# A transformer block with attention and routed experts: attention without loops, another output part, routing and scatters moved ahead of the weight splits

## What was changed

- POOL scatters first, and splits the weights of experts 0 to 3 behind the scatters; before, experts 0 to 2 were split ahead of them.
- ACT sends the zeros for the scattered rows at the start of the base tiles, and the four expert loads behind them.
- The routing's eight pieces run behind base tiles 0 to 4; the positions are known behind tile 3 (before: tile 6).
- Base tiles are transposed from where they lie; before, each was copied into `xt_in` by a DMA.
- Attention is written out as 32 units with constant waits; the stand-in units at both ends are gone.
- The output product is one fp32 product of `ct` and `wo`; before, three fp32r products of parts, made by ACT and POOL for every tile. All 16 context tiles have places of their own, eight are loaded during attention, residual rows have four places and not two, and the sums of the first two tiles are made during unit 30. The last unit is normalised behind output tile 2 (before: 4).

```diff
 # POOL
-            for e in range(RING - 1):
-                split(e)
             pool.wait_ge(s_zero, 16 * 4)
             pool.wait_ge(r_pos, 2)
             for t in range(NT):
                 for s in range(2):
                     pool.indirect_dma_start(xd, bass.IndirectOffsetOnAxis(ap=pos[:, s, t:t + 1], axis=0),
                                             xs[:, t, :], None).then_inc(s_disp, 16)
-            split(RING - 1)
+            for e in range(RING):
+                split(e)
 # DVE, between the base tiles
-            between = [route_rank, route_rank2, route_select, route_counts, route_tiles, route_slots, route_positions,
-                       route_experts]
+            between = [[route_rank, route_rank2], [route_select], [route_counts, route_tiles], [route_slots, route_positions],
+                       [route_experts]]
 # PE, x_T
-                    last = tr(bank[0][:, k * P:(k + 1) * P], xt_in[:, h, k * P:(k + 1) * P], ident)
+                    last = tr(bank[0][:, k * P:(k + 1) * P], (xs[:, n, :] if l is None else xt_in[:, h, :])[:, k * P:(k + 1) * P], ident)
 # attention, PE
-            weighted(None, -1, 7, True, False)
-            with pe.Fori(0, UNITS // UN) as it:
-                for lu in range(UN):
-                    for kt in range(8):
-                        scores(it, lu, kt)
-                        fill_pair(it, lu, kt)
+            for lu in range(UNITS):
+                for kt in range(8):
+                    scores(lu, kt)
+                    if lu + 2 < UNITS:
+                        fill_pair(lu + 2, kt)
...
 # output, PE
-                pe.wait_ge(o_lo, t + 1)
+                pe.wait_ge(o_ct[t], 16)
                 if t >= 2:
                     pe.wait_ge(o_done, t - 1)
                 for c in range(PAIRS):
-                    for j, (a, b) in enumerate([(ct_hi, wo_hi), (ct_hi, wo_lo), (ct_lo, wo_hi)]):
-                        last = mm(bank[h][:, 0:D], a[:, t % 4, c, :], b[:, c, :],
-                                  start=c == 0 and j == 0, stop=c == PAIRS - 1 and j == 2)
+                    last = mm(bank[h][:, 0:D], ct[t][:, c, :], wo[:, c, :], start=c == 0, stop=c == PAIRS - 1)
 # output, POOL
-            for t in range(NT):
-                pool.wait_ge(o_hi, t + 1)
-                nc.gpsimd.tensor_tensor(ct_lo[:, t % 4, :, :], ct[:, t % 4, :, :], ct_hi[:, t % 4, :, :].bitcast(F32),
-                                        ALU.subtract).then_inc(o_lo, 1)
 # DVE, unit UNITS - 2
+                if lu == UNITS - 2:
+                    route_weights()
+                    dve.wait_ge(s_bias, 16)
+                    rows_sum(0)
+                    rows_sum(1)
 # SP, in the units
+                if lu == UNITS // 2 + 2:
+                    for t in range(4):
+                        load_rows(t)
+                if UNITS // 2 + 3 <= lu < UNITS // 2 + 3 + TB:
+                    load_ctx(lu - UNITS // 2 - 3)
...
```

More of the change, by code:

```diff
@@ L116, in build @@
         KT = KT4[:, 0, :, :]
-        y_stage.append(KT_raw[:, 1, :, :].rearrange("p a b -> p (a b)"))
+        ct_at = [big[:, o:o + 8 * P] for o in (23552, 24576, 25600, 26624, 13312, 14336)]
+        ct_at += [KT_raw[:, 1, g, :] for g in range(2)] + [big[:, kt * 8 * P:(kt + 1) * 8 * P] for kt in range(8)]
+        ct = [a.rearrange("p (c q) -> p c q", c=8) for a in ct_at]
         QT_raw, QTs = sb_both("QT", [P, 4, QH])
@@ L224, in build @@
         t_cst = [sem(f"t_ctx_stored{i}") for i in range(2)]
[L225 to L228, removed]
         o_w = sem("o_w_in")
-        o_in = [sem(f"o_tile_in{i}") for i in range(2)]
-        o_ct = [sem(f"o_ctx_in{i}") for i in range(4)]
+        o_in = [sem(f"o_tile_in{i}") for i in range(4)]
+        o_ct = [sem(f"o_ctx_in{i}") for i in range(NT)]
         o_y = [sem(f"o_rows_picked{i}") for i in range(4)]
@@ L274, in base_part @@
             return raw[:, low], w[:, third], w[:, low]
-        fills = [[(lu, j) for j in range(16)] for lu in (-2, -1)]
+        fills = [[(v, j) for j in range(16)] for v in range(2)]
         items = PRO[:4] + fills[0] + PRO[4:] + fills[1]
@@ L313, in _, with load_x @@
                         sp.dma_start(kb[ds(row, P), :, :], stack[:, h, NH:NHK, :].rearrange("p (c e) k -> p c (e k)", e=2)).then_inc(a_qst[h], 16)
[L316 to L323, removed]
+            def load_x(n, h, first=False):
+                if not first:
+                    sp.wait_ge(f_xtp, n - 1)
                 k = n - NT
@@ L356, in move_xy, with load_q, load_k, load_v @@
                         store_y(n - 1, (n0 + h + 1) % 2)
[L358 to L364, removed]
+            for h in range(2):
+                load_x(NT + h, h, first=True)
+                store_y(NT - 3 + h, 1 - h)
+            move_xy(18, NT)
+            def load_q(v):
+                sp.dma_start(q_nat[:, v % 4, :, :], qd[v * QH:(v + 1) * QH, :].rearrange("(t p) c -> p t c", p=P)).then_inc(t_q[v % 4], 16)
+            def load_k(g):
                 for e in range(2):
                     sp.dma_start(k_nat[:, :, e * ST:(e + 1) * ST],
-                                 kd[ds(it * (UN // 8 * L) + g // 2 * L, L), g % 2 * ST:(g % 2 + 1) * ST].rearrange("(t p) c -> p t c", p=P)).then_inc(t_k, 16)
-            def load_v(it, g):
+                                 kd[g // 2 * L:(g // 2 + 1) * L, g % 2 * ST:(g % 2 + 1) * ST].rearrange("(t p) c -> p t c", p=P)).then_inc(t_k, 16)
+            def load_v(g):
                 sp.dma_start(v_nat[:, g % 2, :, :],
-                             vd[ds(it * (UN // 8 * L) + g // 2 * L, L), g % 2 * DV:(g % 2 + 1) * DV].rearrange("(t p) c -> p t c", p=P)).then_inc(t_v[g % 2], 16)
+                             vd[g // 2 * L:(g // 2 + 1) * L, g % 2 * DV:(g % 2 + 1) * DV].rearrange("(t p) c -> p t c", p=P)).then_inc(t_v[g % 2], 16)
             for h in range(2):
                 sp.wait_ge(a_qst[h], 16 + 48 * (NT // 2))
-            sp.wait_ge(s_tail, 16 * 3)
             sp.wait_ge(f_xtp, NT)
             for v in range(4):
-                load_q(v, v)
-            load_k(0, 0)
-            load_v(0, 0)
+                load_q(v)
+            load_k(0)
+            load_v(0)
             move_xy(NF - 2 - (NT + 18) - 1, NT + 18)
@@ L402, in load_max, with store_ctx, load_ctx, load_rows @@
                                  md[v % 2, e * QT:(e + 1) * QT, :].rearrange("(o t) p -> o (t p)", o=1)).then_inc(t_mx[v % 2], 16)
-            store_max(None, -2)
+            def store_ctx(u):
+                sp.wait_ge(t_nrm, u + 1)
+                sp.dma_start(cd[u * P:(u + 1) * P, :], ctx_nrm[:, u % 2, :]).then_inc(t_cst[u % 2], 16)
+            xo = x.rearrange("b (t p) d -> (b t) p d", p=P)
+            def load_ctx(t):
+                b, tb = divmod(t, TB)
+                half, q0 = divmod(tb, QT)
+                units = (b + 1) * UNITS // 2 - 1 + half
+                sp.wait_ge(t_cst[0], 16 + 16 * ((units + 1) // 2))
+                sp.wait_ge(t_cst[1], 16 + 16 * (units // 2))
+                if b:
+                    sp.wait_ge(t_pv, 8 * (UNITS - 1) + tb + 1)
+                    sp.wait_ge(t_add, 6 * (UNITS - 1) + ADDS[tb])
+                src = cd[P * b * 16:P * (b + 1) * 16, :].rearrange("(c s p) q -> s p c q", s=2, p=P)
+                sp.dma_start(ct[t], src[half, :, :, q0 * P:(q0 + 1) * P]).then_inc(o_ct[t], 16)
+            def load_rows(t):
+                if t >= 4:
+                    sp.wait_ge(o_done, t - 3)
+                sp.dma_start(fx[:, t % 4, :], xo[t]).then_inc(o_in[t % 4], 16)
+                sp.dma_start(fy[:, t % 4, :], yd[t * P:(t + 1) * P, :]).then_inc(o_in[t % 4], 16)
+            store_max(0)
             for n in (NF - 4, NF - 3, NF - 2, NF - 1):
@@ L408, in _ @@
                 sp.wait_ge(f_ys[h], YS_ALL[h])
-            load_max(None, -2)
-            store_max(None, -1)
+            load_max(0)
+            store_max(1)
             sp.dma_start(wo, w_out.rearrange("(c p) d -> p c d", p=P)).then_inc(o_w, 16)
[L412 to L431, removed]
@@ L453, in load_rows @@
-            def load_rows(t):
-                if t >= 2:
-                    sp.wait_ge(o_done, t - 1)
-                sp.dma_start(fx[:, t % 2, :], xo[t]).then_inc(o_in[t % 2], 16)
-                sp.dma_start(fy[:, t % 2, :], yd[t * P:(t + 1) * P, :]).then_inc(o_in[t % 2], 16)
-            for t in range(NT + 2):
-                if t < NT:
-                    load_ctx(t)
-                if t >= 2:
-                    load_rows(t - 2)
+            for lu in range(UNITS):
+                if lu + 4 < UNITS:
+                    sp.wait_ge(t_misc, misc_index(lu - 3, "T1") + 1)
+                    load_q(lu + 4)
+                if lu + 1 < UNITS:
+                    load_max(lu + 1)
+                g = lu // 4 + 1
+                if lu % 4 == 0 and g < GROUPS:
+                    if lu:
+                        sp.wait_ge(t_pv, 8 * lu)
+                    load_v(g)
+                if lu % 4 == 2 and g + 1 < GROUPS:
```

(154 more changed lines are left out.)

334 lines of the change are left out of this document (106 added, 228 removed).

## The program it belongs to

```python
x = L0_attn_x                                # (2, 1024, 256), 2048 tokens
xn = _layernorm(x)
# attention: 16 query heads of 16, 4 key/value heads (keys of 16, values of 64)
qkv = xn @ W_attn; q, k = rope(q), rope(k)
probs = softmax(q @ k.T / 4)
attn = (probs @ v).reshape(2, 1024, 1024) @ W_out + b_out
# feed-forward: a base network for every token, and 2 of 8 experts for each
base = silu_mul(xn @ base_gate_up) @ base_down          # 256 -> 2*512 -> 256
w, idx = top_k(softmax(xn @ gate_w), 2); w = w / w.sum()
ffn = base + sum_e comb[:, e] * (silu_mul(xn @ expert_gate_up[e]) @ expert_down[e])
out = x + attn + ffn
```

## Baseline

| what | value |
|---|---|
| time, median of 3 runs | 1032.27 us (1029.63 to 1032.32) |
| the profiled execution: its time / its span | 1029.38 us / 1027.4 us |
| busy over the span: PE, DVE, POOL, ACT | 89%, 68%, 65%, 45% |
| 77 to 103 us: PE busy, DVE busy, POOL busy, clock | 17.07, 22.64, 21.81 us, 0.80 |
| 103 to 128 us: PE busy, DVE busy, POOL busy, clock | 13.26, 18.28, 7.82 us, 0.73 |
| 154 to 180 us and 180 to 206 us: PE busy | 25.74 us, 18.27 us |
| 500 to 900 us (attention): PE busy, POOL busy, ACT busy | 392.91, 380.27, 260.17 us |
| 940 to 1027 us (output): PE busy, DMA share by stretch | 56.6 of 87 us, 0.48 to 0.75 |

### One profiled run, no edit

How to read it: one execution, slowest core, us unless ns; L and a number is a source line. 1 busy time by engine, 2 the same in 40 slices (tenths; PEclk the granted TensorE clock), 3 DMA queues, 4 the chain that set the end, 5 groups by cost and what they waited for, 6 DMA issues and landing times.

```text
span 1027.4 us, 17993 instructions
## 1 busy us (share of the span) xinstructions
PE 912.4 (89%) x5026; PEld 497.8 (48%) x5027; DVE 696.0 (68%) x1020; ACT 460.9 (45%) x749; POOL 670.8 (65%) x373
## 2 busy tenths in 40 slices
PE   4866599699989999799999999989999999993776
PEld 2545488588778777433333333323333333331776
DVE  5848765344545666477777777858778778775867
ACT  2541122122223222366666666656666666663221
POOL 2548347304533000299999999979999999996533
PEclk9898799899999999999999999999999999997988
DMA  6798445233361112212223122221222321225464
GB/s 214 220 260 295 127 163 181 90 112 105 110 174 52 42 41 58 78 32 73 59 52 101 53 52 57 73 80 48 56 59 64 92 68 32 62 68 158 146 205 133
DMA packets 143252, 106.50 MB, mean 104 GB/s; under 512 B 38916, under 2 KB 133124, under 8 KB 142664
## 3 DMA queue, kind: packets, MB, share of 16 engines
q1 hardware_dynamic: 127080, 75.80, 25.5%
q0 software_dynamic: 4736, 14.68, 4.3%
q10 hardware_dynamic: 11360, 15.08, 4.3%
HBM read 57.42 MB, written 42.08 MB: 97 GB/s over the span
## 4 chain that ended last, share of the span: by engine, by line
PE 67%; DVE 9%; DMA 8%; issue 6%; POOL 4%; ACT 3%; SPq 2%; ACTq 0%; POOLq 0%; DVEq 0%
PE ps L1311 25%; PE ps_s L1303 10%; PE ps L1191 7%; PE ps_f L1170 7%; PE ps_f L1294 5%; PE ps L1268 3%; POOL xd L520 3%; PE ps_s L1170 3%; DMA wrk<-yd 2%; PE ps L1261 2%; ACT r_eq L751 2%; DMA xt_in<-xd 2%; DVE wrk L1095 2%; PE ps_f L1177 2%; DMA kd<-wrk 2%
## 5 line engine op out<-in xcount | busy, mean ns | idle before, releaser
L995 DVE TENSOR_REDUCE mpart<-ps_f 128x2 f32<-128x1024 f32 x256 | 309.2, 1218 | 126.3 <-PE ps_f L1294 113.0
L746 ACT ACTIVATE big<-ps_s 128x1024 f32<-128x1024 f32 x256 | 261.7, 1022 | 133.1 <-PE ps_s L1303 132.4
L564 POOL TENSOR_TENSOR big<-big 128x1024 f32<-128x1024 f32 x128 | 298.8, 2375 | 0.5
L1311 PE MATMUL ps<-big,mid 128*64 128x512 f32 x1032 | 280.3, 619 | 5.4 <-ACT r_eq L751 1.4
L574 POOL TENSOR_TENSOR big<-big 128x1024 f32<-128x1024 f32 x64 | 151.4, 2366 | 25.7 <-ACT big L746 24.9
L1303 PE MATMUL ps_s<-QT_r,KT_r 64*128 64x512 f32 x512 | 128.1, 497 | 5.6 <-issue 2.4
L1303 PEld LDWEIGHTS ps_s<-QT_r,KT_r 64*128 64x128 f32 x512 | 47.9, 183 | 174.8 <-ACT big L746 132.0
L1294 PE MATMUL ps_f<-KT_r,QT_r 64*128 64x512 f32 x512 | 101.9, 394 | 0.0
L1311 PEld LDWEIGHTS ps<-big,mid 128*64 128x64 f32 x1032 | 51.4, 135 | 103.0 <-issue 86.1
L1370 PE MATMUL ps_s<-big_r 128*128 128x256 f32 x384 | 55.7, 312 | 33.5 <-DVE wrk L1100 18.0
L1170 PE MATMUL ps_f<-big_r,xT_hi 128*128 x232 | 76.9, 412 | 0.0
(11 more groups left out here) (163 smaller groups left out, 1450.4 us busy)
## 6 DMA issues: line engine op xcount, KB each, us to landing
mid<-qd SPq DMA_DIRECT2D x36, 256.0 KB, 2.9
cd<-big SPq DMA_DIRECT2D x33, 256.0 KB, 2.1
qd<-wrk SPq DMA_DIRECT2D x16, 512.0 KB, 3.3
big<-cd SPq DMA_DIRECT2D x16, 512.0 KB, 5.7
yd<-wrk SPq DMA_DIRECT2D x55, 128.0 KB, 1.7
mid<-kd SPq DMA_DIRECT2D x20, 256.0 KB, 3.7
xt_in<-xd SPq DMA_DIRECT2D x39, 128.0 KB, 2.1
big<-L_ffn_expert_gate_up ACTq DMA_DIRECT2D x4, 1024.0 KB, 8.9
```

What stands on the lines that cost most here:

```text
L564: nc.gpsimd.tensor_tensor(o, o, probs[:, kt, :, :], ALU.add).then_inc(t_add, 1)
L746: nc.scalar.activation(probs[:, kt, :, :], ps_s[:, :].rearrange("p (h q) -> p h q", h=2), ACT.Exp, scale=SCALE).then_inc(t_e, 1)
L995: V.tensor_reduce(mpart[:, lu % 2, 4 * qt:4 * qt + 4].rearrange("p (e k) -> p e k", k=2)[:, :, kc], ps_f[kc][:, :].rearrange("p (e k) -> p ...
L1311: last = mm(ps_ctx[e * DV:(e + 1) * DV, :], v_nat[:, g2, kt, :], probs[:, kt, e, :], start=start, stop=stop)
```

## Timing with the edit

Faster: a run takes 5.4% less time than it did.

The kernel after took 975.05 us (median of 4 runs, 974.53 to 976.35), the one before 1031.43 us beside it. The ratio is 0.9457 with a 95% interval of 0.9439 to 0.9475, a gain of 56 us. The forecast was 970 us.

The account below looks back on a forecast made before the run. Base tiles were bound by PE waiting for DVE and DVE for POOL, attention by busy PE and POOL, output by waits for POOL's splits and DVE's sums. 15 + 4 + 43 = 62 us, from 1032 to 970, range 943 to 995.

Parts of the forecast that it names:

- the term for attention: Attention: stand-ins, the loop's turn and two units' maxima go, about 4 us; PE and POOL lose no work.
- Base tiles: Base tiles: with splits behind the scatters and fewer routing tiles, expert tiles start near 172 us, a gain of 15 us.
- The step: Base tiles: routing steps held until a POOL split of 6.65 us ended would run unhindered, freeing some 17 us.
- Expert tiles: Expert stage, after the base tiles: it starts earlier but itself stays as it is.
- the stand-ins, the loop's turn and two units without maxima: Attention: the items whose removal was to save about 4 us together.
- Output part: From the last attention product to the end: 53 us instead of 96, a gain of 43.
- The mis-sized term: Output part: an fp32 product of 264 columns is busy 0.30 us, so 128 take some 39 us.
- The way to the other side: Attention fed instructions too slowly, 2 us lost in each of 32 units, plus splits 5 us late: 1040 us; slower 0.03.

## Looking back

### Why the prediction was right, and where its sizes were off

The forecast was 970 us with a range of 943 to 995, the time 975. Its three terms were 15 us from the base tiles, 4 from attention and 43 from the output part; measured 18 (19 less the 1 that the expert tiles took back), 2 and 35. Part of the closeness is luck: the term for attention is small only because a gain of 13.6 us met a loss of 11.9 that was not foreseen, and in the base tiles the zeros took back 4.4 us of a larger gain.

**The main cause.** The change takes POOL's long instructions out of the stretches in which DVE makes sums and compares of operands in SBUF, and asks for the output part's data ahead of time. POOL's two roles show in two runs. With nothing but the weight splits moved behind the scatters, the kernel before fell from 1028.8 to 1011.1 us. With one POOL subtraction per output tile and two places for the rows put back into the kernel after, it rose to 991.3 us, and its output tiles came at the old pace (67.8 us from first to last, 68.2 before, 53.1 after). How the two share the pace was not run apart; in the kernel before, the chain that ended last between its first and last finished tile is 62% sums of DVE and 32% row transfers with their issue, with no product and no making of parts in it. The third part is the loads ahead: the kernel after with its two early sums moved behind attention took 963.0 us, and the same with nothing loaded ahead 974.4.

**Base tiles: right, 18 us for 15.** The step was that routing steps which ended as POOL's split of 6.65 us ended would run unhindered. (That is the split beside the compare; the sum had one of 6.74 us beside it.) The sum of 128x1024 went from 6.84 to 1.23 us and the compare from 6.32 to 0.23. The Trainium skill has the rule in "SBUF — State Buffer", section "Who interferes with whom": a DVE instruction with two SBUF inputs contends with a GpSimd instruction that reads SBUF, and one in a two-port mode contends with GpSimd for a shared pair of ports, which whoever issues first gets for the whole instruction. For the sum, which has two SBUF inputs, the trace agrees: it began at 85.16 us, the split beside it ended at 84.17 + 6.74 = 90.91, and the sum ended 1.1 us behind that, about its own length. The compare has one SBUF input; in which mode it ran, no row shows. The page also says that a DVE instruction with at most one SBUF input, outside those modes, is not touched. That agrees as well: in the kernel before, a reduction of one operand in SBUF took 1.22 us beside a split, as it does alone, and the four splits now run from 153 to 192 us beside the steady tiles, whose DVE steps each read PSUM, and these kept their 0.42 and 0.69 us throughout. So the splits cost nothing where they now stand. One row does not fit the page's order of issue: late in attention a sum of two SBUF operands that began 0.57 us ahead of two of POOL's adds, beside a POOL DMA issue, took 5.51 us and ended only behind them; there the measurement decides.

Timeline of the kernel before (start, length, engine, line, instruction):

```profile
84.17 6.74 POOL L511 TENSOR_TENSOR big_r<-big,big_r 128x3072 fp32r<-128x3072 f32 x1
...
90.88 3.72 POOL L509 TENSOR_SCALAR big_r<-big 128x3072 fp32r<-128x3072 f32 x1
92.03 1.22 DVE L891 TENSOR_REDUCE rank<-r_gt 128x128 f32<-128x1024 f32 x1
```

The forecast put the scatters near 115 us and the first split's end near 165, ahead of the base tiles' end. It was 112.5 and 162.7. What it did not see was that zeros sent first cost time: four transfers at the head of ACT's queue took up to 3.7 us each to issue, and put off the first tanh and every base tile by 7 us. With zeros and loads in the old order the kernel took 968.7 us, some 6 us less than the change. The fewer routing pieces, to which the forecast gave a share of the gain, do carry one: with eight pieces the changed kernel took 984.1 us, and PE waited 10.5 us for the first expert rows. By the first down product of an expert tile the 19.2 us are 17.5 from the splits' place, 6.1 from fewer pieces together with transposing in place, and 4.4 lost again to the zeros; the 6.1 compare two kernels that differ in both.

**Expert tiles: right.** From the first to the last down product they took 222.6 us before and 223.6 after.

**Attention: 4 us forecast, 2 measured, as the difference of two larger ones.** The forecast counted the stand-ins, the loop's turn and two units without maxima, and nothing against them. Written out, attention does run 13.6 us faster (506.0 to 492.4 us, seen where the early sums were moved behind the last unit), but the early sums of two output tiles cost 11.9 us of it: beside POOL's adds a step on 128x16 elements took 11.25 us, ACT waited 10.7 us for DVE, and the last exponentials and products came behind it. The forecast knew that POOL holds up such sums and did not apply it to the sums that the change itself puts beside POOL. With them behind the last unit the kernel took 963.0 us. Where the 13.6 us come from was not tested apart; the unit's pace fell from about 15.8 to 15.4 us, and the one turn of the loop shows as an issue gap of 2.4 us.

**Output part: right in kind, 35 us for 43.** The mis-sized term is the price of the product. The forecast read 0.30 us from the row of the early fp32 products, which holds 64 records, and took a record for a product; 16 tiles with 2 such products each make 32, with two records each, so the row says 0.61 us a product. The 128 products took 56.1 us and not 39, that is 0.44 us each and 3.5 us a tile, and they set the pace of the part (PE busy 56.7 of the last 59.4 us). That is more than the 53 us forecast for the whole part. DVE's 1.8 us of sums a tile and 9.7 MB of transfers (164 GB/s over 59.4 us) fit underneath. The three fp32r products before were busy 55.7 us, so the other product in itself gave nothing; the gain is idle time. In the 24.1 us from the last context product to the first finished tile, which became 4.5, the chain of waits of before shows three things one after another: about 8 us until the DMA queue was past the stand-in units' maxima, 9 us of context and row transfers, and 7 us of sums beside POOL's splits.

```profile
931.35 1.20 DVE mpart L995
...
936.50 3.64 DMA QT_r<-md
...
944.61 4.67 DMA wrk<-yd
...
951.04 2.51 DVE wrk L1095
953.57 2.52 DVE wrk L1096
```

What each of the three was worth at this place no run shows: with nothing loaded ahead the first tile was finished hardly later (910.9 us against 910.3, in kernels without the early sums), and the 11.4 us were lost behind it.

**The way to the other side** was a written-out attention starved of instructions. It did not come: from 440 to 850 us the profile of the kernel after shows no wait of PE's products at all, where before the largest was that turn of the loop, 2.4 us.

### What to carry to other kernels

Before placing work on POOL, look at which DVE steps run beside it. Steps that read PSUM ran on untouched, and so did a reduction of one SBUF operand; sums of two SBUF operands and compares or additions with a constant (TENSOR_SCALAR), however short, waited for POOL, and whatever waits for those steps in order waits too. This goes for a few early sums moved in beside POOL as much as for the work moved away. And before looking for a cheaper product, look at the idle time of the engine that makes it: here PE was busy for 56 us before and after, and the gain lay in rows, contexts and sums that came late.

### What the runs showed of the hardware that was not expected

A DVE step can wait for more than one POOL instruction. With POOL's adds of about 2.35 us issued without a gap, a step on 128x16 elements that began at 886.12 us ended at 897.37, right when the fifth add since its start and the last before a short pause ended (897.33 us); in the variant with late sums the same step took 7.03 us and ended as the last add of attention did. The sum behind it began at 897.90 us, 0.57 us ahead of the next two adds, and still ended only behind them (903.41 against 903.10 us). And four issues of large writes of zeros, in a row on ACT's queue, took 0.4, 0.7, 2.6 and 3.7 us, where with other work between them each took 0.4. What held the later ones up is not shown; ACT's first tanh came only behind them.
